# First norm's statistics moved into the first steps, and the expert weights split one step sooner

### Which function is being tuned?

```python
x = x + attn(layernorm(x))     # Q, K, V; scores over 7 neighbours; softmax
                               # fw = softmax * conn, renormalised; out @ wo.T + bo
                               # conn: softmax of a 3-layer gelu network per head
x = x + moe(layernorm(x))      # top 2 of 8 experts, silu(x w1) * (x w3) @ w2
# layernorm(x) = (x - mean) / sqrt(var + 1e-5)
```

### Which lines change?

All eight chunks keep their moments of the first norm. VectorE and GpSimd do the first norm's part for chunks 0 and 1 in step -6, 2 and 3 in step -5, and one chunk in each of the steps -4 to -1; ScalarE's normalise stays where it was. ScalarE's copies and GpSimd's subtractions of the expert weights stand one step sooner, from step -2 to step 5, and the loads are issued to match.

```diff
@@ -126,7 +126,7 @@
         neg_half = sb("neg_half", [P, NT])
 
         stats1, stats2 = (sb(f"stats{j}", [P, NT, 6]) for j in (1, 2))
-        moments1 = sb("moments1", [P, 2, NT, 2])
+        moments1 = sb("moments1", [P, NC, NT, 2])
         moments2 = sb("moments2", [P, 2, NT, 2])
         xnT = sb("xnT", [P, CH])
         top_score = sb("top_score", [P, NT, H])
@@ -291,6 +291,7 @@
 
 
         STEPS = range(-6, NC + 2)
+        EARLY = {-6: (0, 1), -5: (2, 3), -4: (4,), -3: (5,), -2: (6,), -1: (7,)}
 
         def tile_steps(first, last, stages):
 
@@ -338,10 +339,10 @@
             sp.dma_start(w2_sb[:], w2.rearrange("e (j p) d -> p e j d", p=P)).then_inc(ffn_loaded, 16)
             sp.wait_ge(zero_ready, 1)
             sp.dma_start(token_rows[T:T + P, :], zero_rows[:]).then_inc(x2_stored, 16)
-            for n in range(6):
+            for n in range(8):
                 load_w(n)
             for c in range(NC):
-                for n in range(6 + 2 * c, min(8 + 2 * c, 2 * E)):
+                for n in range(8 + 2 * c, min(10 + 2 * c, 2 * E)):
                     load_w(n)
                 sp.wait_ge(x2n_ready, c + 1)
                 sp.wait_ge(weights_ready, c + 1)
@@ -389,7 +390,7 @@
 
             def ln1(c):
                 pool.wait_ge(ln1_stats, c + 1)
-                scale_and_bias(moments1[:, c % 2], ln1_scaled)
+                scale_and_bias(moments1[:, c], ln1_scaled)
 
             def add_bias(c):
                 if c == 0:
@@ -437,10 +438,11 @@
                 on(add, i, 1)
                 on(add, i, QUAD)
                 on(add, i, 3)
-                on(ln1, i + 6)
+                for c in EARLY.get(i, ()):
+                    ln1(c)
                 on(add_bias, i + 1)
-                on(split_w, i + 1, 0)
-                on(split_w, i + 1, 1)
+                on(split_w, i + 2, 0)
+                on(split_w, i + 2, 1)
 
 
             pool.wait_ge(places_ready, 1)
@@ -506,7 +508,7 @@
                 act.wait_ge(ln1_scaled, c + 1)
                 if c >= 2:
                     act.wait_ge(x_turned, c - 1)
-                normalise(moments1[:, c % 2], x_tok[:, c * NT:(c + 1) * NT, :], xn[:, c % 2], xn_ready)
+                normalise(moments1[:, c], x_tok[:, c * NT:(c + 1) * NT, :], xn[:, c % 2], xn_ready)
 
             def ln2(c):
 
@@ -572,7 +574,7 @@
                 on(qkv_out, i + 4)
                 on(x2nT_out, i - 2)
                 on(exp, i + 1)
-                on(w_hi_out, i + 1)
+                on(w_hi_out, i + 2)
                 on(gap_out, i - 2)
                 on(xnT_out, i + 5)
                 on(fwT_out, i + 1)
@@ -693,9 +695,7 @@
 
             def ln1(c):
                 dve.wait_ge(x_loaded[c], 16)
-                if c >= 2:
-                    dve.wait_ge(xn_ready, c - 1)
-                measure(x_tok[:, c * NT:(c + 1) * NT, :], stats1, moments1[:, c % 2], ln1_stats, c)
+                measure(x_tok[:, c * NT:(c + 1) * NT, :], stats1, moments1[:, c], ln1_stats, c)
 
             def qk(c, w):
                 if w in POOL_W:
```

### Where does the old version spend its time?

The page is one execution under the profiler, slowest core; times in us unless marked ns, Lnnn a source line. Parts: engine busy times, 40 slices in busy tenths (PEclk is TensorE's granted clock), DMA queues, the critical chain, the costliest instruction groups (busy, mean ns, idle before and its releaser), DMA issues.

```text
span 468.6 us, 7622 instructions
## 1 busy us (share of the span) xinstructions
PE 375.6 (80%) x2074; PEld 286.9 (61%) x2074; DVE 289.7 (62%) x843; ACT 200.2 (43%) x408; POOL 300.7 (64%) x328
## 2 busy tenths in 40 slices
PE   1869997989788677832479999999999999999900
PEld 1324554655546355621368888888888888788700
DVE  2655877698998988649844455444554455444245
ACT  4743531623213212227525555555555555455500
POOL 3543988998789956507646666666666666666400
PEclk9998999999998987755679999999999999999965
DMA  8462100002102020010011111111111111111079
GB/s 219 109 194 81 46 23 23 2 0 69 35 33 69 0 68 25 23 45 1 1 34 41 47 47 47 51 47 47 47 49 50 46 47 48 46 47 47 28 230 318
DMA packets 26950, 28.49 MB, mean 61 GB/s; under 512 B 3553, under 2 KB 21345, under 8 KB 26913
## 3 DMA queue, kind: packets, MB, share of 16 engines
q1 hardware_dynamic: 21520, 17.75, 13.2%
q0 software_dynamic: 4544, 9.39, 7.4%
q10 hardware_dynamic: 848, 0.89, 0.7%
HBM read 19.06 MB, written 8.95 MB: 60 GB/s over the span
## 4 chain that ended last, share of the span: by engine, by line
PE 55%; DVE 19%; POOL 11%; DMA 6%; issue 5%; ACT 2%; SPq 1%; ACTq 0%; DVEq 0%; POOLq 0%
PE ps_att L1111 12%; PE ps_fw L1102 6%; PE ps_proj L959 4%; PE ps_proj L1093 3%; PE ps_exp L1095 3%; PE ps_exp L1093 3%; PE ps_proj L1095 3%; PE ps_proj L1094 3%; PE ps_exp L1094 3%; DVE values L789 2%; DVE attn_mem L868 2%; POOL values L428 2%; DMA xn_mem<-token_rows,slot_meta 2%; DVE products L711 2%; POOL products L412 2%
## 5 line engine op out<-in xcount | busy, mean ns | idle before, releaser
L472 POOL DMA_INDIRECT parts<-values,slot_meta x71 | 70.0, 985 | 51.2 <-ACT values L620 50.3
L465 POOL DMA_INDIRECT xn_mem<-token_rows,slot_meta x71 | 69.2, 975 | 26.5 <-issue 21.0
L919 DVE TENSOR_TENSOR soft_b<-soft_a,ps_exp 128x512 f32<-128x512 f32 x71 | 48.8, 688 | 53.2 <-ACT soft_a L607 48.1
L1111 PE MATMUL ps_att<-w_sb,hidT 128*128 x568 | 75.2, 275 | 0.6 <-ACT values L620 0.5
L1111 PEld LDWEIGHTS ps_att<-w_sb,hidT 128*128 128x128 f32 x568 | 69.0, 192 | 0.9 <-issue 0.9
L607 ACT ACTIVATE soft_a<-ps_proj 128x512 f32<-128x512 f32 x71 | 42.5, 598 | 44.8 <-PE ps_proj L1095 44.8
L971 PE MATMUL ps_score<-products,heads 128*112 128x512 f32 x112 | 57.2, 605 | 2.1 <-DVE products L711 1.3
L613 ACT COPY hidT<-ps_fw 128x512 f32<-128x512 f32 x71 | 41.5, 585 | 37.8 <-PE ps_fw L1102 37.7
L428 POOL TENSOR_TENSOR values<-values 128x512 f32<-128x512 f32 x32 | 44.8, 1402 | 11.7 <-DVE values L789 10.6
L899 DVE CAST hi_mem<-ps_tr 128x128 fp32r<-128x128 f32 x71 | 20.7, 292 | 51.0 <-PE ps_tr L1078 51.0
L789 DVE TENSOR_TENSOR values<-ps_exp,attn_mem 128x512 f32<-128x512 f32 x56 | 37.8, 683 | 17.1 <-PE ps_exp L1012 12.9
(11 more groups left out here) (144 smaller groups left out, 730.2 us busy)
## 6 DMA issues: line engine op xcount, KB each, us to landing
w_raw_mem<-in_w SPq DMA_DIRECT2D x16, 256.0 KB, 3.7
attn_mem<-parts SPq DMA_DIRECT2D x8, 512.0 KB, 7.4
token_rows<-x2n SPq DMA_DIRECT2D x8, 260.0 KB, 3.7
x_tok<-in_x SPq DMA_DIRECT2D x8, 256.0 KB, 6.3
out_y<-x_tok SPq DMA_DIRECT2D x8, 256.0 KB, 5.3
xn_mem<-token_rows,slot_meta POOLq DMA_INDIRECT x71, 2.6
parts<-values,slot_meta POOLq DMA_INDIRECT x71, 2.3
w_raw_mem<-in_conn ACTq DMA_DIRECT2D x1, 504.9 KB, 8.0
```

The source lines that it names most:

```text
L465: nc.gpsimd.indirect_dma_start(out=xg[r], out_offset=None, in_=token_rows[:, :], in_offset=bass.IndirectOffsetOnAxis(ap=slot_meta[:, s, 0: ...
L472: nc.gpsimd.indirect_dma_start(out=parts[:, :], out_offset=bass.IndirectOffsetOnAxis(ap=slot_meta[:, s, 2:3].bitcast(U32), axis=0), in_=y[ ...
L919: nc.vector.tensor_tensor(hid[:, r % 2, :], sil[:, r % 2, :], ps_up[r % 2][:], ALU.mult).then_inc(hid_ready, 1)
L1111: last = nc.tensor.matmul(ps_y[:, 0:D], hidT[:, r % 2, j * P:(j + 1) * P], w2_sb[:, bass.ds(e, 1), j, :].rearrange("p a d -> p (a d)"), st ...
```

### How long did it take before?

| | |
|---|---|
| median of 3 runs | 473.74 us (471.08 to 474.25) |
| profiled execution | 470.56 us, span 468.6 us |
| mean granted TensorE clock | 0.914 |
| busy share PE / DVE / ACT / POOL | 80% / 62% / 43% / 64% |
| GpSimd busy in 45 to 60 us and in 60 to 75 us | 14.64 and 13.64 us of 15 |
| w2 load issued | 25.54 us |
| first four loads of w1 and w3 issued | 31.81 to 33.68 us |
| first four loads, issue to landing | median 5.7 us, at most 6.2 us (over the first six) |

### What was predicted before the run?

It took a chain through all engines to bound the start up to about 42 us, then almost wholly GpSimd to about 80 us. Its terms, +7.5 +0.5 -2.15 -0.5, made about +5 us: 478.7 us, range 474.5 to 482.

### Did it help?

Slower: a run takes 1.3% more time than it did.

The kernel takes 479.25 us (478.22 to 480.43, four runs) against 473.38 us before; the ratio is 1.0132 with a 95% interval of 1.0084 to 1.0181. That is 5.9 us more. The profiled execution took 480.24 us with a span of 478.4 us, where before it was 470.56 and 468.6. Executions more than 1.5% above the fastest of the same kernel are left out of the medians; there are two, of 471.96 and 476.99 us, one in each of the last two experiments.

What follows compares the result with a forecast made beforehand.

Steps and rivals of the forecast that it cites:

- ScalarE stands still on loads that are not there yet: Step -2: ScalarE idles from 29 to about 37.5 us, copies 1.1, then needs 0.6 + 1.65 + 1.6; exponential 7.5 us later.
- The doubled statistics of the first steps: First two steps: doubled measures delay VectorE's first piece of the connection weights by up to 1 us, summed as +0.5.
- GpSimd in steps 0 and 1: One first-norm scaling leaves each step: 2.15 us saved in step 0; 0 to 1 in step 1, where TensorE leads.

Runs made afterwards that it cites:

- the last two experiments: Changed kernel with chunk 3's statistics one step later and weights as before, 466.51 us; changed kernel with four expert loads ahead of the down weights, 472.76 us.

### Why was the prediction right?

It said 478.7 us, slower by about 5, from four terms. The total holds (479.25 us against 473.38, 5.9 us more), and its largest term was the cause; that the total came so close is partly luck, as two terms were off in opposite directions.

- **The main cause: ScalarE stands still on loads that are not there yet (said: 7.5 us).** ScalarE runs its list in order. The change put its copies of the first two expert weights ahead of the transposed copy of chunk 3, the normalise of chunk 4 and the last exponential of the connection network, in a step in which these weights have not landed: their loads are issued behind the 2 MB load of the down weights and a 65 KB store. In the trace after, ScalarE waits 10.81 us for them and the exponential's table load slips from 32.79 to 44.73 us. Moving the weights alone cost 8.0 us (480.36 against 472.35); with the statistics moved as well they cost 8.5 to 9.55 (479.25 against 469.7 with the weights put back; the lower figure is each against the kernel before of its own series). Issuing the first four expert loads ahead of the down weights, with everything else of the change in place, cut the wait to 2.67 us and the time to 472.76 us, 0.2 above the kernel before. So by the medians the late loads account for 5.7 of the 8.5 us or more; what the other 3 us are is open. The 7.5 us were right in kind and a little large: in the trace with the weights alone the weights landed by 36.23 us and not 37.5, and the table load slipped by 6.8 us; the rest of that run's 8.0 us comes behind it. The prediction also rounded down twice: its own addends make 8.05 us for the stall, and 5.35 for the sum that it gives as about 5.
- On the chain, the Trainium skill agrees ("PSUM — Partial Sum Buffer", section "Engine vs sequencer instructions"): it says that the queues of ScalarE, VectorE and GpSimd are strictly first in, first out. The trace after agrees: the transposed chunk lay finished from 34.06 us, and ScalarE took it at 42.59, behind the copies. Of the loads it says ("DMA: Bandwidth & Descriptors", section "Two DMAs through the same engine are not ordered") that within one queue of one DMA engine descriptors start in order, and that a later one's completion doesn't mean that an earlier one has finished writing. The traces fit the starting in order and do not test it: behind the 2 MB the copies began 4.7 us after the first load's issue (36.71 and 41.38), and with the expert loads issued first 2.6 us after it (26.39 and 29.00).
- **The doubled statistics of the first steps (said: up to 1 us of delay; mis-sized).** VectorE waits for chunk 3 to arrive before it does the first piece of the connection network, 15.55 us instead of 12.37, and ScalarE's gelu and evictions hang on that piece. Taking chunk 3's statistics one step later gained 3.2 us (466.51 against 469.7) where the weights were put back; with the whole change the median fell by 1.5 us (477.73 against 479.25), which is not clear of noise. The prediction had counted only the work in front of the piece, and not the wait for the chunk's load.
- **GpSimd in steps 0 and 1 (said: 2.15 and about 0.5 us saved; about right in sum).** In step 0 GpSimd leads, and from its first product to that of step 1 it takes 16.53 us after and 18.28 before: 1.75 us, less than 2.15 because the bias add behind the norm takes 1.68 us instead of 1.23. For step 1 the prediction took TensorE for the leader. That was so in the trace of before, where its granted clock was 0.50 from 82 to 84 us. In the run with only the weights a step sooner, at a clock of 1.00, GpSimd led, and the step's scaling was worth 1.2 us. That makes 3.0 us where 2.65 were counted.
- **The moved statistics as a whole** are a gain: 2.65 us by themselves (469.7 against 472.35), and 5.84 (466.51) without the wait for chunk 3. The change was slower only because the weights came along.
- **What was missed:** before, ScalarE also waited 1.59 us for GpSimd's scaling of chunk 4 ahead of the exponential. Moved earlier, the scaling ends in time; with the stall in front the wait would have been covered either way, as in the run with only the weights a step sooner, where it is gone too.

The sum came out closer than its parts: the early delay, counted at 0.5 us, was 1 to 2.7 us too small, and against it stand the savings, 0.3 us too small, and the stall's slip, 0.7 too large. The 5.9 us of the medians are not divided further: the traces of before and after stand 9.8 us apart, and part of that differs from run to run.

### What carries over to other kernels?

When an instruction that waits for a transfer is moved forward in an in-order engine, look up when the transfer lands and what stands behind the instruction: here 1.3 us of copies held the exponential of a chain through all engines by about 7 us. The loads must move forward with their consumers, or ahead of a larger one that is needed only later; here that took the loss away, and leaving the weights where they stood was still 3 us faster (469.7 against 472.76). The same holds for statistics that are filled into an idle stretch: VectorE was idle there, but its next piece of critical work then waited for a chunk that it didn't need.

### What was not expected?

The same six projections of chunk 1 took 5.49 us in one kernel and 3.26 us in another that has the same instructions up to there, while the granted clock read 1.00 in both stretches; the clock column doesn't explain it, and it put 2.2 us into a trace. Behind the stall it does show. TensorE did nothing from about 37 to 47 us and the granted clock read 0.50 from 40 us, its lower level of 1.2 GHz; the projections at 47.60 us took 5.33 us, where before, after 3.92 us of idling and at 0.56 to 0.59, they took 4.45.

The medians don't add up exactly: the weights a step sooner cost 8.0 us alone, 8.5 to 9.55 with the moved statistics, and 11.2 (477.73 against 466.51) with chunk 3 later. A part can be the granted clock: the stretch from step 3 to the last residual add took 87.80 us at 0.90 in the traces of before and after and 90.07 to 90.57 at 0.87 in the other five, with the same work. Why the clock fell lower there is open.
